# Own K, V, Q and G from 16-bit parts, with x row-normed ahead of the split

**Trace summary.** How to read it: one execution, slowest core, us unless ns; L and a number is a source line. 1 busy time by engine, 2 the same in 40 slices (tenths; PEclk the granted TensorE clock), 3 DMA queues, 4 the chain that set the end, 5 groups by cost and what they waited for, 6 DMA issues and landing times.

```text
span 410.2 us, 5688 instructions; the slowest of 8 cores (385.2 to 410.2 us)
## 1 busy us (share of the span) xinstructions
PE 401.5 (98%) x2072; PEld 250.6 (61%) x2072; DVE 301.9 (74%) x437; ACT 249.3 (61%) x420; POOL 69.9 (17%) x110
## 2 busy tenths in 40 slices
PE   8999999999999999999999999999999999999993
PEld 7886644444444444444444467888988888778652
DVE  3838887637787867669989767899788895666465
ACT  5559878876678687686867954534511466555400
POOL 1069414022130320304400200000000400000001
PEclk9888888888888888899999999999999999999997
DMA  7998025530447370801517184036000000000002
GB/s 216 307 314 275 15 52 160 149 104 1 142 129 213 131 205 14 232 14 53 151 53 217 60 239 141 14 102 197 10 0 2 1 2 2 2 0 2 2 26 78
DMA packets 12412, 41.26 MB, mean 101 GB/s; under 512 B 1376, under 2 KB 1632, under 8 KB 12256
## 3 DMA queue, kind: packets, MB, share of 16 engines
q1 hardware_dynamic: 12240, 40.83, 33.5%
q10 hardware_dynamic: 144, 0.07, 0.1%
HBM read 39.85 MB, written 1.05 MB: 100 GB/s over the span
## 4 chain that ended last, share of the span: by engine, by line
PE 81%; DVE 12%; issue 3%; ACT 2%; POOL 1%; POOLq 0%; DVEq 0%; ACTq 0%
PE work L559 36%; PE state L559 20%; PE work L868 6%; PE state L868 4%; PE work L579 3%; PE state L907 3%; PE state L579 3%; PE work L907 2%; PE state L722 1%; PE state L818 1%; DVE code_sum L1476 1%; DVE codes L1461 1%; DVE below L1459 1%; DVE code_sum L1479 1%; DVE code_sum L1474 1%
## 5 line engine op out<-in xcount | busy, mean ns | idle before, releaser
L559 PE MATMUL state<-kv_parts 128*128 128x512 f16 x336 | 88.9, 416 | 0.2
L559 PEld LDWEIGHTS state<-kv_parts 128*128 128x128 f16 x336 | 34.3, 105 | 45.0 <-issue 31.0
L1349 DVE SCALAR_TENSOR_TENSOR kv_parts<-t,factors,kv_parts 128x512 f16<-128x512 f32 x56 | 46.7, 841 | 8.7 <-ACT kv_parts L1047 4.4
L559 PE MATMUL work<-w_t,x_odd 128*128 128x512 f16 x144 | 38.3, 415 | 0.0
L1047 ACT ACTIVATE kv_parts<-t,factors 128x512 f16<-128x512 f32 x44 | 31.6, 719 | 1.1
L559 PE MATMUL work<-w_t,x_even 128*128 128x512 f16 x120 | 31.8, 414 | 0.0
L1040 ACT ACTIVATE t<-t,rest 128x512 f32<-128x512 f32 x33 | 23.7, 717 | 12.6 <-DVE t L1437 12.3
L1437 DVE TENSOR_TENSOR t<-work,of_p_p 128x512 f32<-128x512 f32 x22 | 15.2, 689 | 19.7 <-ACT of_p_p L1058 10.9
L559 PE MATMUL work<-w_pairs,x_odd 128*128 128x512 f16 x108 | 28.4, 414 | 0.0
L559 PEld LDWEIGHTS work<-w_t,x_odd 128*128 128x128 f16 x144 | 15.1, 105 | 20.2 <-issue 13.8
L907 PE MATMUL state<-codes,hT 128*128 128x512 fp8e4 (+2 forms) x128 | 23.9, 326 | 0.0
(11 more groups left out here) (220 smaller groups left out, 838.6 us busy)
## 6 DMA issues: line engine op xcount, KB each, us to landing
rows<-x_rows SPq DMA_DIRECT2D x14, 512.0 KB, 7.3
x_raw<-x_pairs SPq DMA_DIRECT2D x12, 512.0 KB, 8.2
stage_r<-w_ffn SPq DMA_DIRECT2D x10, 512.0 KB, 6.0
stage_e<-w_ffn SPq DMA_DIRECT2D x8, 512.0 KB, 4.4
stage_s<-w_ffn SPq DMA_DIRECT2D x8, 512.0 KB, 6.1
stage_c<-w_ffn SPq DMA_DIRECT2D x8, 512.0 KB, 4.3
late<-w_late SPq DMA_DIRECT2D x6, 512.0 KB, 5.3
raw_vk<-w_vk SPq DMA_DIRECT2D x8, 256.0 KB, 6.8
```

Source lines behind the costliest of these rows:

```text
L559: mm = pe.matmul(dst, lhs(a), rhs(b), start=start and n == 0, stop=stop and n == 2, skip_group_check=True)
L1349: dve.scalar_tensor_tensor(out=parts_of(use, 1), in0=slot32(use), scalar=factor(OF_KV), in1=parts_of(use, 0), op0=ALU.mult, op1=ALU.subtra ...
```

**Starting point.**

| | before |
|---|---|
| time, median of 2 runs | 411.93 us (411.74 to 412.13) |
| profiled execution, its own time | 411.88 us |
| span of its slowest core (core 1) | 410.2 us |
| spans of cores 0, 1, 4, 5 | 409.5, 410.2, 409.7, 410.0 us, granted clock 0.92 |
| spans of cores 2, 3, 6, 7 | 385.3, 386.0, 385.2, 385.9 us, granted clock 0.99 to 1.00 |
| busy on core 1: TensorE, VectorE, ScalarE, GpSimd | 401.5, 301.9, 249.3, 69.9 us |
| pairs of chunks end, own stage begins (core 1) | about 236 us |
| first output projection begins, first residual add | 311.60 us, 317.47 us |

**Task.**

```python
xn = x * rsqrt(mean(x * x, axis=-1) + eps)          # rms norm of each row
q, k, v = silu(xn @ Wq.T), silu(xn @ Wk.T), silu(xn @ Wv.T)
g = sigmoid(xn @ Wg.T)

def step(kv, qkv):                                  # blocks of 64 tokens
    qt, kt, vt = qkv
    s = (qt @ kt.T) * tril
    ot = s @ vt + qt @ kv
    return kv + kt.T @ vt, ot

o = scan(step, 0, (q, k, v)) * g
x = layernorm(x + o @ Wp.T)
wu, wg, wd = ternary(W_up), ternary(W_gate), ternary(W_down)
#   ternary(w) = clip(round(w / s), -1, 1) * s,  s = mean(|w|) + 1e-8
x = layernorm(x + (silu(x @ wu.T) * (x @ wg.T)) @ wd.T)
```

**Change tried.**

- Own x is loaded raw, multiplied by the row norms (spread over the partitions by TensorE in the last pair) and then split into 16-bit high and low parts, in the last pair.
- Own K takes the 16-bit parts of Wk that the pairs use; the half of Wv that the pairs do not hold is loaded again, scaled and split in pair 3. Wq and Wg are scaled by factors made from their own sums of squares, and then split in 16 bits.
- The silu of K, V and Q and the tanh of G read the banks directly, with one scale factor; VectorE's products of banks and norms go.
- The squares of own x go to pairs 3 and 8; those of Wq and Wg are taken in the last two pairs. The loads follow.
- In each pair, VectorE makes the low part of the previous pair's first V ahead of its sum for the second K.
- The sums of codes are taken in another order among the own stage's work; some buffers lie elsewhere.

The diff, cut to its core:

```diff
@@ -86,10 +84,8 @@
          + [use for use in OWNED if use[0] != "g"])
 ORDER_FULL = {use: n + 1 for n, use in enumerate(FULL)}
 ORDER_SPLIT = {use: n + 1 for n, use in enumerate(SPLIT)}
-BY_ROWS = [use for use in SPLIT if use[0] not in ("k", "q") and use not in PAIRED]
-BY_COLUMNS = [use for use in OWNED if use[0] in ("k", "q", "g")]
+BY_ROWS = [use for use in EARLY[:2] + EARLY[FIRST:] + EARLY[2:FIRST] + PLAIN + OWNED]
 ORDER_ROWS = {use: n + 1 for n, use in enumerate(BY_ROWS)}
-ORDER_COLUMNS = {use: n + 1 for n, use in enumerate(BY_COLUMNS)}
 OWN_RING = [("n", 0)] + OWNED
 ORDER_OWN = {use: n for n, use in enumerate(OWN_RING)}
 
...
@@ -528,21 +522,28 @@
                 sp.dma_start(rows_own[:], x_own_rows).then_inc(rows_own_loaded, 16)
                 sp.wait_ge(ssq_ready, PREFIX)
                 for n in range(2):
-                    load_late(XO + n)
+                    load_late(n)
+            if q == 2:
+                sp.wait_ge(bank_full, len(EARLY) + len(PLAIN))
+                for k in range(2):
+                    sp.dma_start(v_raw[:, k, :], w_vk[k, V_]).then_inc(v_raw_loaded, 16)
+                sp.dma_start(rows_first_own[:], x_own_rows).then_inc(first_own_loaded, 16)
+                sp.wait_ge(tlo_ready, 4)
+                for n in range(2):
+                    sp.dma_start(own_raw[:, 2 * n:2 * n + 2, :], x_own_t[n]).then_inc(own_raw_loaded, 16)
+            if q == 9:
+                sp.wait_ge(ssq_own_ready, TT)
+                sp.wait_ge(wpairs_lo, 4)
+                for n in range(4):
+                    sp.dma_start(late_raw[:, n // 2, 2 * (n % 2):2 * (n % 2) + 2, :], w_late[n]).then_inc(late_raw_loaded, 16)
             for n in loads_at(q):
                 load_piece(n)
-        for n in range(2):
-            load_late(WQ + n)
         sp.wait_ge(product_done, product(PAIRS - 1, "P4"))
         sp.wait_ge(abs_done, PIECES)
         for n in range(2):
             load_piece(first_late_code + n)
-        for n in range(2):
-            load_late(WG + n)
         for n in loads_at(PAIRS):
             load_piece(n)
-        for n in range(2):
-            load_late(WP + n)
 
         for tt in range(TT - 1):
             sp.wait_ge(out_ready, tt + 1)
...
@@ -635,6 +634,15 @@
                 elif t == KT - 1:
                     mm.then_inc(chunk_done, 1)
 
+        def spread_own_norms():
+
+            pe.wait_ge(rms_own_ready, 1)
+            pe.wait_ge(quarter_silu, quarter(PAIRS - 2, V_A))
+            for t in range(TT):
+                mm = pe.matmul(norm_bank(PAIRS)[:, t * P:(t + 1) * P], rms_own[:, t:t + 1].broadcast_to((P, P)), ident[:],
+                               start=t == 0, stop=True, skip_group_check=True)
+            mm.then_inc(row_spread, 1)
+
         def pair(q):
 
             last_a, last_b = chunks_of(q - 1)
@@ -651,6 +659,8 @@
             multiply(q, bank_x, A12, k_rows(2))
             if q + 1 < PAIRS:
                 spread_norms(q + 1)
+            else:
+                spread_own_norms()
             add_to_state(last_a)
             pe.wait_ge(xlo_ready, x_split(q))
             pe.wait_ge(snapshot_taken, snapshot(q, "P1"))
...
@@ -752,25 +762,24 @@
         for q in range(1, PAIRS):
             pair(q)
 
-        pe.wait_ge(rms_own_ready, 1)
-        free_bank(("n", 0))
-        for t in range(TT):
-            mm = pe.matmul(bank(("n", 0))[:, t * P:(t + 1) * P], rms_own[:, t:t + 1].broadcast_to((P, P)), ident[:], start=t == 0,
-                           stop=True, skip_group_check=True)
-        mm.then_inc(row_spread, 1)
-        pe.wait_ge(latelo_ready, WQ)
-        own_transposed("k", w_kv[:, K_], 0)
+        pe.wait_ge(own_lo, 2)
+        own_transposed("k", w_pairs, 0)
+        pe.wait_ge(late_squared, 4)
+        pe.wait_ge(own_scaled, 2)
+        pe.matmul(bank(("n", 0))[:, 0:4], ones[:], late_squares[:], start=True, stop=True,
+                  skip_group_check=True).then_inc(late_spread, 1)
         add_to_state(PREFIX - 2)
-        own_transposed("k", w_kv[:, K_], 1)
+        own_transposed("k", w_pairs, 1)
         add_to_state(PREFIX - 1)
         for m in range(2, KT):
-            own_transposed("k", w_kv[:, K_], m)
+            own_transposed("k", w_pairs, m)
+        pe.wait_ge(wpairs_lo, 4)
         for t in range(TT):
             own_v(t)
         for m in range(KT):
-            own_transposed("q", w_q, m, WQ)
+            own_transposed("q", w_late_parts[:, 0], m, 0)
         for m in range(KT):
-            own_transposed("g", w_g, m, WG)
+            own_transposed("g", w_late_parts[:, 1], m, 2)
         for j in range(TT):
             scores(j)
         pe.wait_ge(kvlo_ready, KT)
...
@@ -958,18 +966,38 @@
                 act.activation(w_kv[:, n, 0, k, :], raw_vk[:, k, n, :], ACT.Copy).then_inc(whi_ready, 1)
 
         def split_late(n):
-            wait_late(act, n)
-            ks = slice(2 * (n % 2), 2 * (n % 2) + 2)
-            if n < WQ:
-                act.wait_ge(piece_coded, max(coded(t) for t, slot in LOADS if slot < RESIDENT and last_load(t) == LOADS.index((t, slot))))
-                dst = x_own[:, 0, ks, :]
-            elif n < WP:
-                act.wait_ge(product_done, product(PAIRS - 1, "P4"))
-                dst = (w_q if n < WG else w_g)[:, 0, ks, :]
-            else:
-                act.wait_ge(bank_full, ORDER_FULL["v", TT - 1])
-                dst = w_out[:, 0, ks, :]
-            act.activation(dst, late[:, n % LATE_SLOTS], ACT.Copy).then_inc(latehi_ready, 1)
+            act.wait_ge(late_loaded[n], 16)
+            act.wait_ge(bank_full, ORDER_FULL["s", TT - 1])
+            act.activation(w_out[:, 0, 2 * n:2 * n + 2, :], late[:, n], ACT.Copy).then_inc(latehi_ready, 1)
+
+        def high_late(n):
+
+            which, ks = n // 2, slice(2 * (n % 2), 2 * (n % 2) + 2)
+            act.wait_ge(late_raw_loaded, 64)
+            act.wait_ge(product_done, product(PAIRS - 1, "P4"))
+            act.wait_ge(late_factors_ready, 1)
+            act.activation(w_late_parts[:, which, 0, ks, :], late_raw[:, which, ks, :], ACT.Copy,
+                           scale=late_factors[:, 2 + which:3 + which]).then_inc(wlate_hi, 1)
+
+        def square_late(n):
+
+            which, ks = n // 2, slice(2 * (n % 2), 2 * (n % 2) + 2)
+            act.wait_ge(late_raw_loaded, 64)
+            act.wait_ge(abs_done, PIECES - 1 if n < 2 else PIECES)
+            act.wait_ge(late_squared, n)
+            act.activation(magnitudes[:], late_raw[:, which, ks, :].rearrange("p k n -> p (k n)"), ACT.Square,
+                           accum_out=late_squares[:, n:n + 1]).then_inc(late_squared, 1)
+
+        def high_own(n):
+
+            ks = slice(2 * n, 2 * n + 2)
+            act.wait_ge(own_scaled, n + 1)
+            act.activation(x_own[:, 0, ks, :], own_raw[:, ks, :], ACT.Copy).then_inc(own_hi, 1)
+
+        def high_first_v():
+
+            act.wait_ge(v_raw_loaded, 32)
+            act.activation(w_pairs[:, 0, KT:KT + 2, :], v_raw[:], ACT.Copy, scale=factor(OF_WEIGHTS)).then_inc(wpairs_hi, 1)
 
         def function_of(use):
 
...
@@ -979,33 +1007,33 @@
         def silu_into_slot(use):
 
             kind, n = use
+            act.wait_ge(bank_full, ORDER_FULL[use])
             if kind == "g":
-                wait_bank_read(act, use)
-                act.activation(gateT[:, n, :], gateT[:, n, :], ACT.Tanh, scale=0.5).then_inc(function_done, 1)
+                act.wait_ge(late_factors_ready, 2)
+                act.activation(gateT[:, n, :], bank(use)[:], ACT.Tanh, scale=late_factors[:, 6:7]).then_inc(bank_read, 1)
                 return
-            e, cols = ORDER_SPLIT[use], columns(use)
-            if scaled(use):
-                wait_bank_read(act, use)
-                act.activation(slot32(use), slot32(use), ACT.Silu).then_inc(function_done, 1)
-                return
-            act.wait_ge(bank_full, ORDER_FULL[use])
+            e = ORDER_SPLIT[use]
             if e > T_SLOTS:
                 act.wait_ge(lo_ready, e - T_SLOTS)
             if kind == "s":
-                act.activation(slot32(use)[:, 0:cols], bank(use)[:, 0:cols], ACT.Copy).then_inc(bank_read, 1)
-            else:
-                act.wait_ge(*((rms_own_ready, 1) if kind == "v" else (rms_ready, 1 if n < FIRST else 2)))
-                norms = rms_own if kind == "v" else rms
-                act.activation(slot32(use), bank(use)[:], ACT.Silu, scale=norms[:, n:n + 1]).then_inc(bank_read, 1)
+                act.activation(slot32(use)[:, 0:columns(use)], bank(use)[:, 0:columns(use)], ACT.Copy).then_inc(bank_read, 1)
+                return
+            if kind in ("k", "v"):
+                back = factor(WEIGHTS_BACK)
+            elif kind == "q":
+                act.wait_ge(late_factors_ready, 2)
+                back = late_factors[:, 4:5]
+            else:
+                act.wait_ge(rms_ready, 1 if n < FIRST else 2)
+                back = rms[:, n:n + 1]
```

(236 more changed lines are left out.)

55 lines of the change are left out of this document (24 added, 31 removed).

**After the run.** Change in run time: +1.3%.

| | before | after |
|---|---|---|
| time, median | 411.77 us (10 runs, 411.54 to 412.37) | 416.07 us (11 runs, 415.24 to 419.77) |
| ratio after to before | | 1.0126, 95% interval 1.0091 to 1.0161 |
| span of core 1, mean granted clock | 410.2 us, 0.920 | 414.3 us, 0.916 |
| span of core 2, mean granted clock | 385.3 us, 0.994 | 392.1 us, 0.987 |
| scalings of banks by VectorE in the own stage | 12 | none |

The change made the kernel slower by 4.3 us. In the profiled execution core 4 ended last, at 418.8 us: its stretch at clock 0.81 began at about 110 us and not at 12 us. The kernels of the experiments ran on other chips, on which the kernel before often had every core at clock 1.00 (389.3 and 388.8 us in the median), so spans of theirs are compared between cores of the same clock.

The account below looks back on a forecast made before the run. TensorE was taken as the limit in the own-token stage of the slower cores. 411.9 - 2.2 (16-bit parts) - 0.3 (code sum moved) + 0.2 (work added to pairs) = 409.6 us, range 407.6 to 411.8.

Parts of the forecast that it names:

- the cost of the work added to the pairs: Pair stage: own x's norms, scaling and splitting, half of V and squares of Wq and Wg there would lose 0.2 us.
- The gain of the 16-bit parts: Own-token stage: 192 matmuls of own K, V, Q and G, 11.7 ns less each, 2.2 us off the path.
- The relief at the output projection: Between last gated part and first residual add: one code sum, 1.00 us of the chain, moves away; counted as 0.3 us.
- VectorE's twelve scalings: Own-token stage: VectorE loses twelve scalings of banks, but TensorE hardly waits for its queue; counted as nothing.
- The strongest rival named: Last pairs: added VectorE and ScalarE work delays K and V parts, a microsecond or two per pair; about 414 us; no separate chance.

**Why the prediction was wrong.**

**The main cause of the measured outcome is the order in which the added work stands in the queues of VectorE and ScalarE.** It makes TensorE run dry twice, for 2.39 us in pair 4 and 2.35 us in the last pair on core 1, and each time TensorE comes back at its lower clock level. With the same work in place and only three orders altered (ScalarE's high part of the new half of V earlier, the last pair's two pieces of codes behind the pair, VectorE's sum for the second K ahead of the previous pair's low part again), the kernel took 384.9 to 387.1 us where the changed one took 394.8 to 395.3 us and the one before 387.6 to 388.8 us (one chip, all cores at clock 1.00).

**The step that failed.** The prediction put the cost of the work added to the pairs at 0.2 us, because ScalarE was busy 40.69 and VectorE 46.82 of 52 us there. It cost 3.88 us in pair 4 and, by estimate, about 4.2 us in the last pair on core 1 (3.60 us measured across the last pair and own K, with the 0.6 us that 11.7 ns for each of the 48 matmuls of own K gives added back). Busy shares over 52 us say how much room an engine has, and nothing of the place in a queue. Two places could have been read from the kernel and the diff:

- In pair 3 VectorE's low part of the new half of V stands behind its sum for the second V, while ScalarE's high part stands behind both V's of the pair. VectorE stood still 3.91 us for it, with two code operations and then a low part of V that TensorE waits for behind it. With ScalarE's operation moved ahead, the interval that holds the stall fell from 20.61 to 15.57 us on a core at clock 1.00.
- In the last pair VectorE had two pieces of codes ahead of the sum that frees TensorE's last bank, where an earlier pair has one at most; in the last pair there was no next pair's x to scale and split. The change put 4.70 us of scaling and splitting own x into that room and left both pieces (235.01 to 239.29 us). With the pieces behind the pair the distance from the spread of the own tokens' norms to own V fell from 32.30 to 28.49 us at clock 1.00.

**The clock behind a gap.** The prediction had no term for a slower clock behind a wait. In the changed kernel at clock 1.00 TensorE stood 4.39 us in pair 4, and then ran its twelve products in 4.45 us instead of 2.76 us, 1.7 us more, so the stall cost 6 us; in the last pair it stood 2.34 us and ran six products in 2.74 instead of 1.46 us. The Trainium skill, in "TensorE: Matmul & The Clock Gate", section "HAM oscillation — how this bites in real kernels", describes this failure: a wait lets the clock gate go back to half rate, and the next work starts cold. The traces agree: behind the gap in the last pair the granted clock was 0.50, the level of 1.2 GHz, for the next 3 us, and the six products took 2.74 us where they take 1.46 us without the gap. Shorter gaps did not do this: behind one of 1.26 us twelve products took 2.76 us, the time of 2.4 GHz, and on a core at 0.81 six products took 1.75 us behind a gap of 0.95 us, as without a gap there.

**What was right.** The gain of the 16-bit parts was put at 11.7 ns a matmul and 2.2 us in all. Own V, Q and G took 30.89 us from the start of V to the scores, for 32.64 before: 1.75 us over 144 matmuls, 12.2 ns each, so by estimate 2.3 us for all 192. The relief at the output projection was put at 0.3 us and is 0.17 us (9.65 us from its start to the first transposition, for 9.82). VectorE's twelve scalings were worth next to nothing, as forecast: the 16-bit rate alone gives 11.7 of the 12.2 ns a matmul. The strongest rival named, that added work in the last pairs delays the parts that TensorE waits for, by a microsecond or two in each, with the time ending at about 414 us, was near in kind: such parts came late. But it was two single places with about 4 us each, one of them in pair 4, and not a loss in each of the last pairs, and the time was 416.07 us.

**A third order.** The change also had VectorE make the low part of the previous pair's first V ahead of the sum for the second K. The prediction did not price it. On cores at clock 1.00 putting the old turn back, on top of the two other edits, took about 2 us off the span (384.6 to 387.4 us with the new turn, 382.2 to 385.1 us without). Why it costs there only in the pairs next to pair 4 is not shown. On cores at 0.81 the pairs with the new turn take 17.46 us each, those of the kernel before 17.46 us too, so it costs nothing there.

**What stays open.** How much of the 4.3 us each order is worth on cores that are at 0.81 from 12 us on was not measured by itself: no execution of an edited kernel with that stretch was profiled. There the two stalls are read from the traces alone. Where the stretch lies matters: in one execution of the changed kernel the core with the stretch from 12 us on spanned 414.3 us and the one with a stretch from about 110 us on 418.8 us; two cores were that late in 4 of its 12 executions (419.5 to 420.5 us). Late stretches can be compared with each other, on different chips: 418.8 and 418.1 us in the changed kernel, 411.9 to 412.5 us with the high part of V moved (stretch from 103 us on), 410.7 us with the last pair's codes moved as well. So the two orders are worth 7 to 8 us there too, if the start of the stretch, 7 us earlier in the edited kernels, does not matter; most of it is V's high part, and in the last pair TensorE had stood only 0.95 us on such a core. Against the kernel before the gain at 0.81 is less sure. With all three edits, where a pair of cores had such a stretch, the kernel took 408.2 to 409.5 us against 411.1 to 411.8 us of the kernel before on one chip (and 418.25 us of the changed one, one execution), but 412.46 us on another chip, where the kernel before showed no such stretch. Where the stretch lay in these executions is not known, and that this explains the 412.46 us was not tested.

**What to carry to other kernels.**

- Work added to an engine with room is priced by its place in that engine's queue: for every new operation, read what it waits for, where the other engine makes that, and what stands behind it that the limiting engine needs. A busy share of 90% hid two stalls of TensorE, and reordering took 10 us off the changed kernel at clock 1.00 without removing an operation.
- When a slot of idle time is filled with something new, look for what had been put there to fill it before; here two pieces of codes stayed ahead of the sum that TensorE waits for.
- Price a gap on a hot TensorE as its length plus a slow restart: here 4.4 us of standing cost 6 us.

**What the runs showed of the hardware.**

A core's stretch at granted clock 0.81 does not always begin at the same place. In the kernel before it lies from about 12 to 174 us on core 1, and behind it, from 180 to 232 us, TensorE is busy for 51.81 of 52.00 us at 1.00. In the changed kernel core 4 had it from about 110 to 273 us, and core 1 beside it as before. On two other chips 14 of 20 executions of the kernel before ran with every core at 0.99 to 1.00 in the mean; on one of them it took 387.6 to 388.8 us so and 411.1 to 411.8 us with one pair of cores at a mean of 0.92. The stretch costs 23 us, five times the effect studied here. It mostly came to pairs of cores: 0 and 1 and 4 and 5 in the profiled executions of before and after, while the other pair of each die kept 1.00. In one execution of the kernel with the high part of V moved it was cores 0 to 3, a whole die, at a mean of 0.92. The Trainium skill, in "TensorE: Matmul & The Clock Gate", section "Seeing it yourself", tells of a current limiter that takes the whole die to 13/16 of the clock and holds it while the load lasts. The level agrees (0.81). The extent mostly does not: in the profiled executions two cores of a die had it and two had not, and it ended, at about 174 us, while TensorE went on being busy for all but 0.19 of 52 us; here the measurement decides.
